# Fused graph layer and mixture-of-experts kernel: the order of TensorE's small products in the first stage, and where the biases are copied

### Which function is being tuned?

```python
x = x + gnn(layernorm(x), adj)     # x is 128 graphs x 128 nodes x 128 features
x = x + ffn(layernorm(x))
# gnn: relu((A_in @ h + eb_in) * sigmoid(h @ w_in + b_in)
#         + (A_out @ h + eb_out) * sigmoid(h @ w_out + b_out)
#         + h * sigmoid(h @ w_loop))
# ffn, for each of 16384 tokens:
gate_logits = xf @ Wg + bg                       # 8 experts
top_w, top_i = top_k(gate_logits, 2); top_w = softmax(top_w)
out = sum over the two experts e:  top_w[e] * (gelu(xf @ W1[e] + b1[e]) @ W2[e] + b2[e])
```

### Which lines change?

- TensorE's `products` is split into four single products a turn. Between the products of the first half it does the two halves of the logits, now of chunk t-5; between those of the second half and after them the two halves of the gates.
- The logits of the last two chunks stay in the turn of chunk t-4, and are issued ahead of the ranks. The last chunk's ranks are issued after the table of units is made.
- `hot` has two buffers; a new semaphore (`s_rread`) tells TensorE that the ranks have been read. The logits move to the other PSUM bank, beside the ranks.
- The rows have five slots in place of four. The last four chunks' scatters signal semaphores of their own, and GpSimd counts them into `s_land`, on which the loads of the second stage wait.
- The biases are copied after the initial loads, before the load of chunk 4, and not between the loads of chunks 10 to 12.

```diff
-        row = sb("row", [P, 4, G, ROW])
+        row = sb("row", [P, RING, G, ROW])          # RING = 5
-        hot = sb("hot", [P, NREG, G + 1], BF16)
+        hot = sb("hot", [P, 2, NREG, G + 1], BF16)
-        got = row[:].rearrange("p r (s j) k -> p (r s) j k", j=BLK)
+        got = row[:, 1:5].rearrange("p r (s j) k -> p (r s) j k", j=BLK)
-        ps_logit = bank[:, 6, 64:64 + G * E].rearrange("p (g e) -> p g e", e=E)
+        ps_logit = bank[:, 7, 256:256 + G * E].rearrange("p (g e) -> p g e", e=E)
...
             for k in range(4, E):
                 load_w(k)
+            biases(0, E)
 
             load_x(chunk_of(4))
             for k in range(4):
                 store_lo(k)
+            with nc.allow_non_contiguous_dma(reason="biases, once"):
+                sp.dma_start(b_dram[:, :, FC], b2).then_inc(s_bias, 16)
...
-            load_x(chunk_of(10))
-            biases(0, E // 2)
-            load_x(chunk_of(11))
-            biases(E // 2, E)
-            with nc.allow_non_contiguous_dma(reason="biases, once"):
-                sp.dma_start(b_dram[:, :, FC], b2).then_inc(s_bias, 16)
-            for k in range(12, CHUNKS):
+            for k in range(10, CHUNKS):
                 load_x(chunk_of(k))
...
                 def ready(k):
-                    if k % AHEAD == 0:
-                        sp.wait_ge(s_row[k // AHEAD], 16 * G * CHUNKS // 4)
-                    for i in range(k // AHEAD + 1, 4):
-                        sp.wait_ge(s_row[i], least[k] & 1023)
+                    if k == AHEAD:
+                        sp.wait_ge(s_land, 2)
+                    sp.wait_ge(s_land, least[k] & 7)
...
-            for k in range(CHUNKS):
+            for k in range(CHUNKS + 1):
                 scatter_rows(Turn(k // UA, k % UA, UA, CHUNKS))
+                if k > PART:
+                    pool.wait_ge(s_late[k - 1 - PART], 16 * G)
+                    pool.sem_inc(s_land, 1)
...
-                    wait_slot(dve, s_row, 16 * G, two, 0)
+                    left = two.index - RING
+                    if left >= 0:
+                        dve.wait_ge(s_row[left % 4], 16 * G * (left // 4 + 1))
...
-                    wait_turn(dve, s_rank, 1, rt_, 0)
-                    dve.tensor_copy(hot[:, :, 0:1], count[:, :, G:G + 1])
+                    dve.tensor_copy(hot[:, rt_.slot(2), :, 0:1], count[:, :, G:G + 1])
...
+            def product(t, k, out):
+                if t.real:
+                    dst, w = (ps_out, adj_out) if out else (ps_in, adj_in)
+                    if not out:
+                        wait_turn(pe, s_h, 2, t, 2)
...
                         wait_turn(pe, s_tin, 2, t, k - 1)
                         wait_turn(pe, s_tout, 2, t, k - 1)
...
+            def logits(t, k):
+                if t.real:
+                    if k == 0:
+                        wait_turn(pe, s_lsum, 1, t, 0)
+                        wait_turn(pe, s_rread, 1, t.back(t.index - ranked_by(t)), 0)
+                    wait_turn(pe, s_h2t, 2, t, 1 + k)
+                    for b in range(4 * k, 4 * k + 4):
+                        last = pe.matmul(ps_logit[:, b, :], h2T[:, b, :], wg_s[:], start=True, stop=True)
+                    if k:
+                        last.then_inc(s_logit, 1)
+
+            LATE = CHUNKS - 2
...
             def turn(t):
-                one, two = t.back(1), t.back(4)
-                products(t.back(2), [0])
+                one, mid, two, three = t.back(1), t.back(2), t.back(4), t.back(5)
+                early = three if three.index < LATE else t.back(TURNS)
                 h2t_before = (s_h2t, 2, two)
+                product(mid, 0, 0)
+                logits(early, 0)
+                product(mid, 0, 1)
+                logits(early, 1)
                 if one.real:
                     transposed(one, lambda b: hs[:, one.slot(2), b, :], s_h, s_ht_ps, h2t_before, -1)
-                products(t.back(2), [1])
-                if one.real:
-                    wait_turn(pe, s_lsum, 1, two, 0)
-                small(one, s_ht, hT, gate_w, lambda b: ps_gate[:, b, 0:3], s_sig, s_gate)
+                product(mid, 1, 0)
+                gates(one, 0)
+                product(mid, 1, 1)
+                gates(one, 1)
                 if two.real:
-                    transposed(two, lambda b: row[:, two.slot(4), b, 0:P], s_h2, s_h2t_ps,
+                    transposed(two, lambda b: row[:, two.index % RING, b, 0:P], s_h2, s_h2t_ps,
                                *(((s_ht, 2, one), 1) if one.real else (h2t_before, -1)))
-                ranks(t.back(5))
-                if two.real:
-                    pe.wait_ge(s_sig, min(t.index, CHUNKS))
-                small(two, s_h2t, h2T, wg_s, lambda b: ps_logit[:, b, :], s_lsum, s_logit)
+                    if two.index >= LATE:
+                        for k in range(2):
+                            logits(two, k)
+                if three.index < CHUNKS - 1:
+                    ranks(three)
```

More of the change, by code:

```diff
@@ L132, in program @@
     PART = CHUNKS - 4
+    RING = 5
     assert CHUNKS % UA == 0 and E == 8 and NU <= P and 16 * NROWS < 1 << 24
@@ L246, in program @@
         b_t = sb("b_t", [P, BR, FC + 1])
-        assert GR * BLK == 4 * G
-        got = row[:].rearrange("p r (s j) k -> p (r s) j k", j=BLK)
+        assert GR * BLK == 4 * G and (PART - 1) % RING == 1 and GR == 4 * AHEAD
+        got = row[:, 1:5].rearrange("p r (s j) k -> p (r s) j k", j=BLK)
         got_i = got.bitcast(I32)
@@ L261, in program @@
         w_raw = []
-        for held in (row[:, 2], row[:, 3]):
+        for held in (row[:, 3], row[:, 4]):
             w_raw += [held.rearrange("p g k -> p (g k)")[:, 2 * H * k:2 * H * (k + 1)] for k in range(2)]
@@ L316, in program @@
         s_rank = sem("ranks_in_psum")
+        s_rread = sem("ranks_read")
         s_slot = sem("rows_placed")
         s_row = [sem(f"row_scattered{i}") for i in range(4)]
+        s_late = [sem(f"late_row_scattered{i}") for i in range(CHUNKS - PART)]
+        s_land = sem("late_chunks_landed")
         s_dve = sem("dve_own")
@@ L507, in first_pass @@
                 early = entries(PASSES, 0, AHEAD, MOST)
-                least = entries(2 * PASSES + 1, 0, EARLY, 16 * G * CHUNKS // 4, 16 * G * PART // 4)
+                least = entries(2 * PASSES + 1, 0, EARLY, CHUNKS - PART + 1, 1)
+                for i in range(4):
+                    sp.wait_ge(s_row[i], 16 * G * PART // 4)
                 def ready(k):
-                    if k % AHEAD == 0:
-                        sp.wait_ge(s_row[k // AHEAD], 16 * G * CHUNKS // 4)
-                    for i in range(k // AHEAD + 1, 4):
-                        sp.wait_ge(s_row[i], least[k] & 1023)
+                    if k == AHEAD:
+                        sp.wait_ge(s_land, 2)
+                    sp.wait_ge(s_land, least[k] & 7)
                 for k in range(AHEAD):
@@ L526, in first_pass @@
                     elif k + AHEAD == EARLY:
-                        for i in range(4):
-                            sp.wait_ge(s_row[i], 16 * G * CHUNKS // 4)
+                        sp.wait_ge(s_land, CHUNKS - PART + 1)
                     rows_in(unit_at(k + AHEAD), now[k])
@@ L607, in scatter_rows @@
                     wait_turn(pool, s_rw, 1, t, 1)
-                    r = t.slot(4)
+                    r = t.index % RING
+                    landing = s_row[t.index % 4] if t.index < PART else s_late[t.index - PART]
                     for b in range(G):
@@ L611, in scatter_rows @@
                                                 in_=row[:, r, b, :], in_offset=None, bounds_check=NROWS - 1,
-                                                oob_is_err=False).then_inc(s_row[r], 16)
+                                                oob_is_err=False).then_inc(landing, 16)
             def split_lo(k):
@@ L713, in norm2 @@
                     for b in range(G):
-                        last = act.activation(row[:, t.slot(4), b, 0:P], row[:, t.slot(4), b, P:2 * P], ACT.Identity,
+                        last = act.activation(row[:, t.index % RING, b, 0:P], row[:, t.index % RING, b, P:2 * P], ACT.Identity,
                                               scale=rstd[:, 1, b:b + 1], bias=shift[:, 1, b:b + 1])
@@ L728, in row_weights @@
                     wait_turn(act, s_margin, 1, t, 1)
-                    act.activation(row[:, t.slot(4), :, W_AT], margin[:], ACT.Sigmoid)
-                    act.activation(row[:, t.slot(4), :, W_AT + 1], margin[:], ACT.Sigmoid, scale=-1.0).then_inc(s_rw, 1)
+                    act.activation(row[:, t.index % RING, :, W_AT], margin[:], ACT.Sigmoid)
+                    act.activation(row[:, t.index % RING, :, W_AT + 1], margin[:], ACT.Sigmoid, scale=-1.0).then_inc(s_rw, 1)
             def turn(t):
@@ L823, in place_ranks, with place_rows @@
                     wait_turn(dve, s_rank, 1, t, 1)
-                    return own(dve.tensor_tensor(ranked[:], ps_rank, hot[:, :, 1:G + 1], ALU.mult))
```

(114 more changed lines are left out.)

5 lines of the change are left out of this document (3 added, 2 removed).

### What did one profiled run look like?

One profiled execution on the slowest core, in us unless ns is written; L12 is line 12 of the kernel. 1 busy time (PEld: TensorE's weight loads), 2 busy tenths in 40 slices (PEclk: granted clock), 3 DMA queues, 4 the chain that ended last, 5 costly groups with the idle time before them and its releaser, 6 DMA issues.

```text
span 766.8 us, 18892 instructions
## 1 busy us (share of the span) xinstructions
PE 690.4 (90%) x5004; PEld 627.9 (82%) x5004; DVE 625.3 (82%) x2129; ACT 514.1 (67%) x1389; POOL 505.2 (66%) x460
## 2 busy tenths in 40 slices
PE   3879999789997549999999999999999999999991
PEld 2557677667675449999999999998999999999990
DVE  5989986799889658887788788887888888888881
ACT  3888878567875317776676677776677777777770
POOL 1534656355666774655768578886888888888883
PEclk9997977688887559999999999999999999999996
DMA  8465869763522257578856867459764543544310
GB/s 252 152 199 162 306 238 108 76 131 106 214 84 78 104 180 194 163 224 279 240 180 216 284 177 193 129 171 349 231 171 129 141 126 98 150 125 124 88 43 15
DMA packets 100336, 127.07 MB, mean 166 GB/s; under 512 B 37367, under 2 KB 61824, under 8 KB 100240
## 3 DMA queue, kind: packets, MB, share of 16 engines
q1 hardware_dynamic: 81600, 83.41, 39.3%
q0 software_dynamic: 17344, 42.51, 17.2%
q10 hardware_dynamic: 1296, 0.14, 0.1%
HBM read 71.41 MB, written 56.99 MB: 167 GB/s over the span
## 4 chain that ended last, share of the span: by engine, by line
PE 45%; DMA 3%; issue 1%; POOL 1%; SPq 0%; POOLq 0%; DVE 0%
PE bank L1262 7%; PE bank L1264 7%; PE bank L1263 7%; PE bank L1276 6%; PE bank L1277 6%; PE bank L1281 6%; DMA w_t<-w_split 3%; PE bank L1290 3%; PE bank L1252 3%; POOL out_dram L645 1%; POOLq L151 0%; SPq L482 0%; SPq L466 0%; DVE row L1137 0%; SPq L476 0%
## 5 line engine op out<-in xcount | busy, mean ns | idle before, releaser
L767 ACT ACTIVATE act_f<-bank,b_t 128x256 f32<-128x256 f32 x560 | 219.7, 475 | 42.7 <-PE bank L1264 38.3
L648 POOL DMA_INDIRECT rows<-row,to_row x140 | 164.8, 1177 | 75.8 <-DVE row L1137 44.5
L645 POOL DMA_INDIRECT out_dram<-row,to_row x140 | 182.5, 1303 | 47.4 <-issue 36.9
L610 POOL DMA_INDIRECT rows<-row,slot_low x128 | 131.8, 1030 | 92.6 <-DVE row L833 57.6
L1125 DVE TENSOR_TENSOR act_lo<-act_f,act_hi 128x1024 fp32r<-128x1024 f32 x140 | 170.4, 1217 | 0.1
L1262 PE MATMUL bank<-in_hi,w_t 128*128 128x256 f32 x560 | 158.6, 283 | 3.1 <-DMA w_t<-w_split 3.0
L1264 PE MATMUL bank<-in_hi,w_t 128*128 128x256 f32 x560 | 157.6, 282 | 0.0
L1263 PE MATMUL bank<-in_lo,w_t 128*128 128x256 f32 x560 | 157.2, 281 | 0.0
L1276 PE MATMUL bank<-act_hi,w_t 128*128 128x256 f32 x560 | 149.6, 301 | 2.9 <-DMA w_t<-w_split 1.9
L1277 PE MATMUL bank<-act_hi,w_t 128*128 128x256 f32 x560 | 137.5, 280 | 0.0
L775 ACT ACTIVATE y_t<-bank,b_t 128x256 f32<-128x256 f32 x140 | 66.5, 475 | 100.7 <-PE bank L1281 100.1
(11 more groups left out here) (173 smaller groups left out, 1242.8 us busy)
## 6 DMA issues: line engine op xcount, KB each, us to landing
row<-rows SPq DMA_DIRECT2D x140, 260.0 KB, 2.9
w_t<-w_split SPq DMA_DIRECT2D x40, 512.0 KB, 5.4
xs<-in_x_dram SPq DMA_DIRECT2D x16, 512.0 KB, 4.3
rows<-ends_rep SPq DMA_DIRECT2D x14, 260.0 KB, 5.2
b_t<-biases SPq DMA_DIRECT2D x140, 2.5 KB
rows<-row,to_row POOLq DMA_INDIRECT x140
out_dram<-row,to_row POOLq DMA_INDIRECT x140
row<-in_L_ffn_W_dram SPq DMA_DIRECT2D x4, 512.0 KB, 9.7
```

The lines of the kernel that those rows point to most:

```text
L610: pool.indirect_dma_start(out=rows, out_offset=bass.IndirectOffsetOnAxis(ap=slot_low[:, r, b:b + 1], axis=0), in_=row[:, r, b, :], in_offs ...
L645: pool.indirect_dma_start(out=out_rows, out_offset=at, in_=got[:, g, j, P:2 * P], in_offset=None, bounds_check=TOKENS - 1, oob_is_err=Fals ...
L648: pool.indirect_dma_start(out=rows, out_offset=at, in_=got[:, g, j, :], in_offset=None, bounds_check=NROWS - 1, oob_is_err=False).then_inc ...
L767: last = act.activation(act_f[:, s, c, :], ps_h[s][:, c, :], ACT.Gelu, bias=b_t[:, w, c:c + 1])
```

### How fast was the old version?

| | |
|---|---|
| time, median of 3 | 773.21 us |
| time of the profiled execution | 768.55 us |
| span of the profile | 766.8 us |
| PE, DVE, ACT, POOL busy | 690.4, 625.3, 514.1, 505.2 us |
| DVE busy between 20 and 120 us | 91.5 of 100 us |
| DVE busy between 120 and 160 us | 27.8 of 40 us |
| DVE busy between 160 and 240 us | 73.5 of 80 us |
| mean granted TensorE clock | 0.914 |

### What was predicted before the run?

VectorE was taken to set the first stage's pace. Gains of 14 us (scatter waits) and 3 us (TensorE order, tail), less 3 us (biases, logits), gave 14 us: 773 to 759 us, between 749 and 770 us 8 times in 10.

### Did it help?

The edit cost 2.1% of the run time.

The changed kernel takes 788.56 us (median of 10 runs, 782.35 to 790.92) where the kernel before takes 771.1 us (median of 10, 767.47 to 776.5). The ratio is 1.0214, with a 95% interval of 1.0181 to 1.0247: slower by about 17.5 us. The profiled execution has a span of 785.7 us against 766.8 us.

What follows compares the result with a forecast made beforehand.

Steps and rivals of the forecast that it cites:

- VectorE sets the pace: First stage: VectorE busy 18.19 of 20 us, so faster TensorE order gives back little more than VectorE's idle time.
- 14 of the 16.7 us of waits on row scatters are won: Before L861 in the first stage: five slots and early bias copies win 14 of 16.7 us of VectorE waits.
- A freer order on TensorE and a shorter tail give 3 us: First stage: products no longer behind 3.47 us of logits, plus shorter tail, give about 3 us, half of L887's 6.0.
- 3 us off for early biases and late logits: First stage: bias copies ahead of chunk 4's load and logits possibly after VectorE's read cost 3 us together.
- The strongest way to a slower time: Late logits hold VectorE 2-3 us most turns, bias copies delay chunk 4 10 us: 785 us; over 1% slower 0.06.

### Why was the prediction wrong?

The prediction was 759 us, faster; measured was 788.6 us, slower by 17.5 us.

**The main cause.** Two new waits made the kernel slower. First, the first half of the gates was put between two adjacency products. It needs a copy that ScalarE makes late, so the product behind it, on which ScalarE's t_in and then VectorE depend, waits as well; VectorE waited 18.4 us in 14 turns. With the gates put behind the products and nothing else altered, the kernel took 778.5 us instead of 788.6. Second, the rows of chunk 14 were placed only after the table of units, so the last scatters ended at some 311 us, and the loads of the second stage, which are issued in order, stopped on them. TensorE stood for 4.8 us and then worked for a while at a granted clock of 0.78 where it had 1.00 before. With the rows placed in the last turn again the second stage was 9.4 us shorter. The time fell by 4.2 us alone, as in the profiled execution the 14 turns ahead took 6 us more, at a lower granted clock (0.86 instead of 0.90); beside the first repair it fell by some 9.5 us (the ratio to the kernel before went from 1.0103 to 0.998). With both repaired, the kernel is as fast as before (0.998, 0.9952 to 1.0008). It is no faster because a third cost remains: the early bias copies lost at the start what they won later, as told below.

**VectorE sets the pace: right, but not alone.** Between 200 and 220 us it was busy for 18 of 20 us before and after. But with 12.0 to 12.7 us of own work in a turn, it is one link of a ring: its last sum releases ScalarE's norm of the next chunk (3.2 us), the second norm follows (3.2 us), then t_in (1.1 us), then VectorE's sums again (6.0 us from the first to the end of the last). This comes to 13.5 us, and with the gates repaired most turns took 13.5 us, with 0.8 us or more of waiting in each. The ring is read from the timelines; no run shortened one of its links.

**14 of the 16.7 us of waits on row scatters are won: near in size, but not by the slots alone, and paid for elsewhere.** The term rested on five slots for the rows and on bias copies made early. The waits did vanish, all of them. With both repairs in place the 14 turns took 190.6 us where there had been 200.9, so 10.3 of the 14 us came; in the changed kernel the wait behind the gates took them back (200.1 us). The slots alone won next to nothing of it. With both repairs and the biases copied at their old place, the 14 turns took 199.8 us: VectorE then waited 5.8 us for a chunk's x, whose load was issued between the two groups of bias copies, and that turn took 21.1 us as against 20.9 us before the change. So the fifth slot without the early copies won 1.1 us and moved the long wait to another place; most of the 10.3 us came with the copies. Early copies with four slots were not run, so whether they need the fifth slot is open.

**A freer order on TensorE and a shorter tail give 3 us: wrong in sign.** It treated the interleaving as removing work from ahead of the products, and did not ask what the gates themselves wait for. The tail from the last write of rows to the first transpose became longer, 36.6 against 35.3 us, and the late placing cost 8.5 us behind it, which the sum did not hold at all.

**3 us off for early biases and late logits: the parts were seen, the size was off.** With both repairs in place, copying the biases early made the start 10.7 us longer (57.0 against 46.4 us up to the second write of rows); in another execution with the early copies, with only the gates repaired, it was 52.3 us, so the cost is 6 to 11 us. VectorE waited 10.7 and 5.9 us in them for chunk 4's load behind the copies. In the changed kernel the gates' delay hid it: moving the biases back alone left the ratio to the kernel before at 1.0224 (1.0214 with them early). Over the whole kernel the early copies were no gain; without them the repaired kernel took 769.5 us instead of 771.8. By the Trainium skill ("DMA: Bandwidth & Descriptors", section "Rules for kernel authors") a pattern whose last dimension is strided becomes one descriptor per element. The trace agrees in kind: each of the eight copies holds 2 KB, reads with a strided last dimension and took 11.0 us (median) to land, and between 26 and 37 us, when they ran almost alone, 2311 packets moved 0.01 MB. The logits cost 4.3 us of waits in the first 240 us; having them behind both products did not change the time (788.3 us). Their move to the next turn was in every kernel measured, so its price is open.

**The strongest way to a slower time** named the bias copies, at 10 us, and the logits, at 2 to 3 us in most turns. The first was real but masked; of the second there were 4.3 us in four turns. The gates and the late placing were missing.

### What carries over to other kernels?

Before an operation is slipped between two others on an in-order engine, look up what it waits for, not how long it runs: 1 us of gate products cost some 10 us, as their input came later than the product behind them needed to start. A wait may be the sign of a cost and not the cost itself: 16.7 us of waits on slots could be removed and the 14 turns still went only from 200.9 to 199.8 us, until the copies that had slowed the scatters were moved as well. A transfer that is moved off a busy stretch has to be paid where it lands, here 9.2 us won against 10.7 us lost. And work put off past the end of a stage is only free if no in-order queue of the next stage waits for it.

### What did the runs show of the hardware?

TensorE's granted clock rose with the change, from 0.914 to 0.929 in the mean, and from 0.80 to 0.99 between 200 and 220 us (the levels are 1.2 and 2.4 GHz), while the kernel became slower. TensorE was busy for less of that stretch, 17.10 us instead of 19.60. The mean clock of the whole kernel was no measure of progress here.

Among kernels with the same order of products and gates the times went with it. Four kernels had the gates between the products: the changed one, the one with the logits behind the products, the one with chunk 14 placed early, and the one with the biases at their old place. The 14 intervals between VectorE's second and last write of rows took 200.1, 203.7, 206.1 and 207.4 us in their profiles, and the granted clock over them was 0.90, 0.88, 0.86 and 0.86. With chunk 14 placed early two neighbouring intervals with nearly the same VectorE work took 14.0 us at 0.99 and 16.5 us at 0.71. With the gates behind the products most intervals took 13.5 us at 0.88. What lowered the clock in one turn and not in the next is not shown.

At the start a delay of 1 us grew to 4 us. In the changed kernel's first turns VectorE and GpSimd:

```profile
31.02 4.19 DVE L913 SCALAR_TENSOR_TENSOR t_sum<-hs,sig,t_sum 128x128 f32<-128x128 f32 x4
```

```profile
31.26 5.08 POOL L622 TENSOR_TENSOR row<-row,w_up 128x512 fp32r<-128x512 f32 x4 [6.04 <-ACT w_up L683]
```

Undisturbed, these four sums take 1.14 us. Here they took 4.19 us, across the start of GpSimd's splitting of the weights; in the kernel before they began 0.9 us earlier, were all but over when GpSimd began at 30.94 us, and GpSimd took 6.12 us instead of 5.08. The Trainium skill ("SBUF — State Buffer", section "Who interferes with whom") says that a VectorE instruction with two SBUF inputs contends with a GpSimd instruction that reads SBUF, and that the one issued second is blocked. The trace agrees: the sums read hs and t_sum, GpSimd reads row and w_up, and the sums still to come when GpSimd began were held up by some 3 us. With the gates behind the products the first such meeting did not happen (first write of rows at 31.8 us instead of 35.8), though a later one did, at 41.5 us. No run took GpSimd's splitting away, so the share of the start that belongs to it was read and not isolated.

Left open: what set the clock in single turns, what the logits' move by a turn costs, and why VectorE's wait for chunk 4's load was 5.9 us in one execution and 10.7 us in another.
